# Adding x to the output in pieces of 0.5 MB with 4 KB runs in place of 1 MB with 8 KB runs

## What was changed

Each accumulating DMA covers 1024 pixels of 128 channels (0.5 MB, runs of 4 KB) in place of 2048 (1 MB, runs of 8 KB), so there are 64 per image. In the projection one is issued after each group from the second pair on, in place of one after each pair: 30 of 0.5 MB in place of 16 of 1 MB. None is issued beside the first pair. In the score stage one is issued after every second copy step of k in place of every fourth, and the two pieces left out at the start follow behind the third chunk's, so that 34 of 0.5 MB stand there in place of 16 of 1 MB.

```diff
-        PIECE = 2048
+        PIECE = 1024
         PIECES = H * W // PIECE
...
-                def pair(j, q, k):
+                def pair(j, q):
                     for s in range(NS):
                         group(j, q, s)
-                    if b > 0:
-                        residual(k, j * 2 + q - k * PIECES)
-
+                        if b > 0:
+                            residual(s, j * 2 + q)
+
+                assert NI == PIECES
                 group(0, 0, 1)
                 if b > 0:
                     for s in range(S):
                         pool.wait_ge(acc_out[s], STORED * b * KC + 16)
-                    residual(0, 0)
-                pair(0, 1, 0)
-                assert NI == 2 * PIECES
-                for k in range(2):
-                    with pool.Fori(max(k * NI // 4, 1), (k + 1) * NI // 4) as j:
-                        for q in range(2):
-                            pair(j, q, k)
+                pair(0, 1)
+                with pool.Fori(1, NI // 2) as j:
+                    for q in range(2):
+                        pair(j, q)
...
-                    if b > 0 and n % 4 == 3:
-                        residual(2, n // 4)
+                    if b > 0 and n % 2 == 1:
+                        residual(2, n // 2)
                 if b > 0:
-                    for f in range(UNITS // 4, PIECES):
+                    for f in range(UNITS // 2, PIECES):
                         residual(2, f)
-                    residual(3, 0)
+                    residual(0, 0)
+                    residual(1, 0)
                     pool.wait_ge(stack_in[1], (b + 1) * 3 * 16)
-                    for f in range(1, PIECES):
+                    for f in range(PIECES):
                         residual(3, f)
```

## What the kernel has to compute

```python
def _criss_cross(q, k, v):
    e_row = jnp.einsum('bchw,bchi->bihw', q, k)
    e_col = jnp.einsum('bchw,bcjw->bjhw', q, k)
    e_col = jnp.where(diag, -jnp.inf, e_col)
    attn = jax.nn.softmax(jnp.concatenate([e_row, e_col], axis=1), axis=1)
    a_row, a_col = (attn[:, :w], attn[:, w:])
    return jnp.einsum('bihw,bchi->bchw', a_row, v) + jnp.einsum('bjhw,bcjw->bchw', a_col, v)

proj = lambda Wm, bm: jnp.einsum('bchw,oc->bohw', x, Wm) + bm[None, :, None, None]   # on _gn(x)
x = x + _criss_cross(proj(Wq, bq), proj(Wk, bk), proj(Wv, bv))
```

## The kernel as it stood

| what | before |
|---|---|
| time, median of three runs | 3553.35 us |
| time of the profiled execution | 3551.52 us |
| its span | 3550.0 us |
| busy PE / DVE / POOL / ACT | 81% / 58% / 53% / 36% of the span |
| DMA queues: q1 (loads), q10 (stores), q0 (x added) | 45.0% / 25.5% / 14.8% of 16 engines' span |
| image 1: projection, scores, attention start near | 950, 1375, 1510 us |

### Its profile

One profiled execution on the slowest core, in us unless ns is written; L12 is line 12 of the kernel. 1 busy time (PEld: TensorE's weight loads), 2 busy tenths in 40 slices (PEclk: granted clock), 3 DMA queues, 4 the chain that ended last, 5 costly groups with the idle time before them and its releaser, 6 DMA issues.

```text
span 3550.0 us, 72109 instructions
## 1 busy us (share of the span) xinstructions
PE 2886.0 (81%) x25884; PEld 1887.9 (53%) x25884; DVE 2043.7 (58%) x3124; ACT 1265.6 (36%) x3056; POOL 1869.0 (53%) x1844
## 2 busy tenths in 40 slices
PE   0699996967799997777689999586779999776666
PEld 0344444867544444677644444585744444466555
DVE  8676678642576678833367666863245555772222
ACT  0233335723133333743223333562413333372222
POOL 0598894000399997100169998400039999704444
PEclk9999998999899998999899999799989999898888
DMA  9799981499978886799978877799988999689999
GB/s 376 279 315 306 318 295 54 157 404 376 355 264 267 280 280 160 166 328 386 385 270 278 285 259 238 142 259 376 372 318 271 268 280 279 163 183 353 383 382 365
DMA packets 529067, 1018.33 MB, mean 287 GB/s; under 512 B 29088, under 2 KB 292256, under 8 KB 516000
## 3 DMA queue, kind: packets, MB, share of 16 engines
q1 hardware_dynamic: 277552, 579.92, 45.0%
q10 hardware_dynamic: 237552, 335.85, 25.5%
q0 software_dynamic: 13824, 100.67, 14.8%
HBM read 678.71 MB, written 438.30 MB: 315 GB/s over the span
## 4 chain that ended last, share of the span: by engine, by line
PE 62%; DMA 18%; DVE 8%; ACT 3%; issue 3%; SPq 2%; POOL 1%; ACTq 0%; POOLq 0%; DVEq 0%
PE banks L593 56%; DMA feed_tiles<-v_rows_scratch 13%; DMA region_w<-v_rows_scratch 2%; DVE region_c L1094 2%; SPq L450 2%; PE banks L618 2%; DVE region_b L1077 2%; DMA out_dram<-region_c 1%; DVE region_a L1158 1%; ACT region_c L870 1%; ACT region_a L868 1%; ACT region_c L884 1%; PE banks L680 1%; PE banks L681 1%; DVE region_c L1082 1%
## 5 line engine op out<-in xcount | busy, mean ns | idle before, releaser
L593 PE MATMUL banks<-region_w,region_b 128*128 128x512 f16 x6144 | 1411.1, 380 | 25.8 <-issue 25.8
L593 PEld LDWEIGHTS banks<-region_w,region_b 128*128 128x128 f16 x6144 | 596.9, 98 | 740.1 <-issue 61.7
L1175 DVE SCALAR_TENSOR_TENSOR region_c<-banks,region_c 128x512 f32<-128x512 f32 x512 | 345.2, 690 | 703.1 <-PE banks L593 364.8
L489 POOL TENSOR_SCALAR region_b<-region_b,vectors 128x512 f16<-128x512 f32 x240 | 181.6, 768 | 1009.5 <-DMA region_b<-x_dram 857.8
L818 ACT ACTIVATE region_b<-banks 128x512 f16<-128x512 f32 x512 | 306.5, 599 | 815.1 <-PE banks L593 813.0
L1048 DVE SCALAR_TENSOR_TENSOR region_b<-banks,region_b 128x512 f16<-128x512 f32 x512 | 352.4, 689 | 412.7 <-ACT region_b L818 408.7
L593 PE MATMUL banks<-region_b,region_w 128*128 128x128 f16 (+1 forms) x3840 | 501.0, 288 | 40.6 <-ACT region_c L884 22.2
L593 PE MATMUL banks<-region_a,feed_tiles 128*128 128x128 f16 x4512 | 306.6, 230 | 193.8 <-DMA feed_tiles<-v_rows_scratch 185.9
L593 PEld LDWEIGHTS banks<-region_b,region_w 128*128 128x128 f16 x3840 | 288.7, 100 | 228.1 <-ACT region_c L884 23.4
L593 PEld LDWEIGHTS banks<-region_a,feed_tiles 128*128 128x128 f16 x4512 | 278.5, 104 | 219.7 <-DMA feed_tiles<-v_rows_scratch 153.4
L884 ACT ACTIVATE region_c<-banks,vectors 128x512 f32<-128x512 f32 x512 | 341.5, 689 | 135.7 <-PE banks L593 86.7
(11 more groups left out here) (124 smaller groups left out, 3972.1 us busy)
## 6 DMA issues: line engine op xcount, KB each, us to landing
region_b<-x_dram SPq DMA_DIRECT2D x156, 1024.0 KB, 11.3
feed_tiles<-v_rows_scratch SPq DMA_DIRECT2D x268, 512.0 KB, 7.4
v_rows_scratch<-region_b ACTq DMA_DIRECT2D x128, 1024.0 KB, 6.7
out_dram<-region_c ACTq DMA_DIRECT2D x256, 512.0 KB, 8.7
out_dram<-x_dram POOLq DMA_DIRECT2D x96, 1024.0 KB, 11.4
feed_tiles<-x_dram SPq DMA_DIRECT2D x64, 1024.0 KB, 11.4
v_scratch<-region_b ACTq DMA_DIRECT2D x64, 1024.0 KB, 9.0
region_w<-v_rows_scratch SPq DMA_DIRECT2D x116, 512.0 KB, 7.2
```

The costliest lines, as they stand in the source:

```text
L489: nc.gpsimd.tensor_scalar(x_high[s][:, k], wide[:, k], norm_scale[:, k:k + 1], norm_bias[:, k:k + 1], ALU.mult, ALU.add).then_inc(pool_cha ...
L593: last = pe.matmul(dst, left[a](k), right[c](k), start=(at == 0), stop=(at == len(passes) - 1))
L1175: nc.vector.scalar_tensor_tensor(out=part, in0=bank4[:, s].rearrange("p (r n) -> p r n", r=R), scalar=ATT_DOWN, in1=part, op0=ALU.mult, op ...
```

## Measured

The kernel now needs 1.2% more time.

The changed kernel takes 3592.43 us, the median of four runs (3586.79 to 3601.25), against 3549.84 us before: 42.6 us slower, ratio 1.0122 with a 95% interval of 1.0095 to 1.0148. The two profiled executions differ by 35.2 us (span 3585.2 against 3550.0 us).

A forecast was written before the change was run, and what follows sets the result against it. TensorE was taken to limit the projection, VectorE's shut-out copies to cost the scores time, and DMA engines to limit the attention (share 1.06). -12 + 16 + 12 = +16 us gave about 3569 us, range 3532 to 3594 us.

The forecast's parts named there:

- A second issue per pair fits into GpSimd's wait in the projection: Projection: GpSimd waits 1.05 or 0.30 us for TensorE before every group, so a second issue of 0.79 us costs nothing.
- More issues among the copies of k are more pauses for VectorE: -12 us: Score stage: pausing GpSimd after every second step gives back about half of VectorE's 9.04 us, some 4 us in three images.
- The bytes moved behind the projection cost 16 us: End of score stage into attention: 1 MB more per image, at 5.5 us of all engines, in three images: +16 us.
- shorter runs 12 us with the shorter score stage: Adding queue: half-length runs are slower per byte, a guessed 4 us per image; with the shorter score stage, +12 us.
- A shorter score stage leaves the adding less time: Score stage: the same bytes have less time there; counted within the +12 us for shorter runs.

## Afterwards

### Why the prediction had the direction right and the main cause wrong

The main cause of the 42.6 us is what the smaller, more frequent pieces of x for the third chunk of 128 channels do in the score stage: GpSimd issues eight DMAs in place of four among its copies of k, and VectorE's copies of q are shut out for longer. In image 1 three of VectorE's instructions took 10.75, 13.66 and 4.09 us, against 9.04 and 6.32 us before, and the score stretches of images 1 to 3 (from the last row score to the joining of the two softmaxes) grew by 28.3 us. With the third chunk changed alone, the kernel took 3572.4 us, 21.5 us more than before, and the scores grew by 28.0 us; with the third chunk alone put back, the changed kernel fell from 3592.4 to 3562.7 us, and the scores to 209.8 us, their length before. So this part is worth 21.5 to 29.7 us of the 42.6.

The prediction said slower, at 3569 us, which was 16 us more than the 3553 us it started from, where 42.6 us came. That the direction was right is in good part luck: the largest part of the loss comes from the stage in which it expected a gain, and the measured time lies inside its range of 3532 to 3594 us although no sum of its terms comes that high. Point by point:

- *A second issue per pair fits into GpSimd's wait in the projection.* Right: three projections took 1258.3 against 1258.7 us, and GpSimd still waits 0.3 us for TensorE before each group.
- *More issues among the copies of k are more pauses for VectorE: -12 us.* Wrong, and the step that failed: the score stretches grew by 28.3 us, 40 us away from the forecast. The evidence was one coincidence: VectorE's wait of 9.04 us in image 1 ended at 1385.88 us, just after GpSimd made an issue at 1384.43 us. The rows around it tell more. GpSimd's copy ahead of the issue ends at 1384.67 us, and its next one starts only at 1387.60, as GpSimd stood still for 1.63 us behind the issue; it was this gap of 2.93 us between two copies that let VectorE in, not the issue. In image 1 of the changed kernel no stop follows the issues among the copies that shut VectorE out for 13.66 us: the next copy starts 0.53 us after each.
- *The bytes moved behind the projection cost 16 us, and shorter runs 12 us with the shorter score stage.* Together 28 us were forecast; the attention grew by 13.1 us. All of the change but the third chunk's part cost 12.7 us over the 3550.1 us of the kernel before in its runs, and the attention took 15.7 us more in it. How it splits stays open: with the two first pieces put back beside the first pair the kernel took 3581.9 us, a gain whose interval overlaps that of the whole change, but its attention kept 930.1 of 930.7 us, so the price of the moved bytes does not show where it was expected. What is left for the attention is the smaller pieces of the other chunks, which no run changed alone. The 4 us per image for shorter runs were a guess that no row showed: the adding queue's time rose from 525 to 588 us of all engines, 21 us per image, of which the three projections, where nearly half of the pieces run, show nothing.
- *A shorter score stage leaves the adding less time.* Right as a mechanism, though it had no part in the outcome, as the score stage became longer. With a stop added behind every issue the scores fell by 18.9 us and the join behind them grew by 18.6 us: a small store on the way to the attention landed after 7.9 instead of 1.8 us, behind pieces that were still under way. The whole kernel took 3588.8 us. With no issue at all among the copies, and those eight pieces behind them, the scores were shortest, 195.1 us, and the kernel slowest, 3609.2 us, its attention 53 us longer than before.

In these traces a copy of q took 13.66 us beside GpSimd's copies and 0.73 us without, and a reduction 0.68 us either way. The Trainium skill, page "SBUF — State Buffer", section "Who interferes with whom", has a mechanism for this: VectorE's copies can take a port pair that they share with GpSimd, which is held as a lock by whoever comes first while the other is blocked, and reductions don't contend. The trace agrees in who waits for whom. By that page the lock lasts for one instruction, and a copy of GpSimd took 1.3 to 1.9 us in that stretch; the trace has VectorE wait through twelve copies of GpSimd in a row, and the measurement decides.

Why the stop behind the issue is missing in the changed kernel is shown by its stores. By the code GpSimd waits ahead of its ninth copy step until the last v of the image has been stored. In image 1 before, that store landed at 1387.43 us and GpSimd went on at 1387.60. In the changed kernel it landed at 1379.98 us, and GpSimd came to the wait only at 1383.45 and ran on. In image 3 of the changed kernel the store landed at 3100.37 us, GpSimd stopped for it, VectorE's next copy took 1.32 us, and that image's score stretch grew by 4.8 us where those of images 1 and 2 grew by 11.7 and 11.8. What stays open is why, in one and the same kind of stretch, VectorE's copies sometimes come in between GpSimd's and sometimes wait for the last of them.

### What to carry to other kernels

Before a DMA issue is put between an engine's operations in the hope of a pause, look at how soon the engine's next operation follows: the pause is the gap between two operations, not the issue itself. When two engines get in each other's way over copies, more and smaller instructions on the side that is not critical can lengthen the wait of the critical one. And a transfer that is moved, or made slower, behind a stage with room meets the next stage's limit, even a store of 96 KB; so a stage that is made faster has to be followed to the next one before the gain is counted.

### What was not expected of the hardware

- VectorE's copy can stay shut out through a whole run of GpSimd's copies: two copies that take 0.73 us each alone took 24.11 us in image 1 of the kernel with no issue among the copies. In images 2 and 3 of that same kernel the first two took about 2.3 us, with GpSimd's copies just ahead of them as long as in image 1, about 1.06 us. What decides between the two was not settled.
- An issue on GpSimd that follows an idle time takes about 0.8 us by its row, but in the changed kernel the next copy starts only 0.53 us after it, and the rows of the copies behind it grow with each issue (1.38, 1.63, 1.91 us) until GpSimd runs idle.
- Halving the pieces, and with them the runs from 8 to 4 KB, raised the engines' time of the adding queue by 12% (588 against 525 us) for the same bytes. With the third chunk alone in small pieces it was 543 us (15.2% of 3570.2 us), with all but the third chunk 570 us (16.0% of 3561.2 us).
